# The state-space stages of a fused four-layer kernel: the split of C on three partition blocks, and one product a state instead of three

## The chip, the cores and the metric

The kernel runs on one core of a Trainium2 chip, as one program in one launch. The metric is the device time of that program in microseconds (us). Before the change it was timed three times; the median is 4862.51 us, the lowest run 4848.75 us and the highest 4863.59 us. The profile that this document reads comes from one more execution, which took 4859.55 us.

## The reference, cut to what matters

The reference is four layers, each an attention-like part and a feed-forward part, with a layer norm after each residual sum. The change lies in the attention-like part of the last layer, which is a bidirectional Mamba block: one state-space scan that runs forward over the tokens, and one that runs backward. On 8 batches of 512 tokens the reference computes, for each direction,

```python
dt, Bm, Cm = jnp.split(x_dbl, [DT_RANK, DT_RANK + D_STATE], axis=-1)
dt = jax.nn.softplus(dt @ W_dt.T + b_dt)
A = -jnp.exp(A_log)
def step(h, inp):
    dt_t, u_t, B_t, C_t = inp
    h = h * jnp.exp(dt_t[:, :, None] * A) + (dt_t * u_t)[:, :, None] * B_t[:, None, :]
    y = jnp.einsum('bdn,bn->bd', h, C_t)
    return (h, y)
...
y = ys.transpose(1, 0, 2) + xc * Dp
y = y * jax.nn.silu(z)
return y @ W_out.T
```

There are 256 channels (d) and 16 states (n). So for each state the kernel has to build a decay and an input, scan them along the tokens, multiply the result by that state's row of C, which is the same for all channels, and add the 16 results.

## The kernel before, in words

The kernel is a sequence of stages with a barrier between them. The last layer's two scans are two stages, both made by `mamba_phase`: tag `mf` is the forward direction, `mb` the backward one. Tiles named below carry the tag in the profile: `mfhc` is `hc` of the forward stage.

A stage works on the 8 batches as sequences of 512 tokens. Channels lie on the 128 partitions in two halves (DI = 2), tokens on the free axis, and the 16 states are a loop. Each engine has its own program that walks the same loop, and semaphores hold them together. For state n of sequence b:

- SyncE spreads the row of B from DRAM to all partitions (`bs`, a ring of four), and GpSimd multiplies it with dt times u (`bu`, L1968, a ring of four; it may run four states ahead of the scan).
- ScalarE writes the decay exp(dt A) into two PSUM banks (L2074, two states deep).
- VectorE scans both halves (`hs`, L2004), then multiplies by C (`hc`, L2013). C has to be in PSUM on all partitions for that.
- TensorE spreads C: `spread_c` (L1864) multiplies a one-hot matrix (`sel`, 16 rows) with C and writes bank `c_ps`. There is one `c_ps`, so the spread of state n + 1 waits until `hc` of state n is done. C is wanted in float32 but the products are bf16, so C is split into three bf16 terms in three tiles of 16 rows (`cs[p][0]` to `cs[p][2]`), and three products add up in the bank.
- TensorE then sums `hc` over the states: `collect` (L1869), two float32 products with the identity, each shown as two MATMUL records.

TensorE's order within a state is: the spread of the next state, then `extras`, then `collect`. The extras are the work for the next sequence, dealt out over the states: at state 0 the output projection of the sequence before and the opening of y (L1876, L1882), at states 1, 2 and 4 two convolution taps each (L1831), at 3 and 5 one, at 7 the projection to dt, B and C (L1839), at 9 and 10 the widening of dt (L1848), at 12 and 13 the z projection (L1858). The last sequence of a stage has only state 0's output work and the z projections.

After the first scan of a sequence VectorE runs `gate` (L1990) for the sequence before: it waits for the last `collect` and multiplies y by silu(z). In the backward stage VectorE also adds the output (`add_out`, L1996), and waits for the output projection for that.

The split of C is GpSimd's: `split_c` (L1948 to L1954) has four instructions, each waiting for the one before: the first term, the rest, the second term, the third term. It stands after state 13's `bu`, and after state 15 come the step sizes of the next sequence (L1958, L1960), and then that sequence's first `bu`.

Ahead of the loop a stage has a setup: VectorE writes `sel` (L2016), then ten scaled identities (`diag`, L2019, L2020); TensorE turns these into rows (L1923), VectorE makes the taps (L2023), and then the first sequence's convolution can begin.

Of the kernel before, what the change touches and what calls it, by code (L numbers as in the profile page):

```python
# [7 lines left out]
F32 = mybir.dt.float32  # L8
BF16 = mybir.dt.bfloat16
I32 = mybir.dt.int32  # L10
U32 = mybir.dt.uint32
ALU = mybir.AluOpType
# [4 lines left out]
P = 128  # L17
D = 128
NB = 8
T = 512  # L20
# [12 lines left out]
NS = 16  # L33
# [117 lines left out]
def build(nc, xT_in, w_in, i_in, c_in, m_in, out):  # L151
    ctx = ExitStack()
    with ctx:
        def sb(name, shape, dt=F32, c=ctx):
            return c.enter_context(nc.sbuf_tensor(name, shape, dt))
# [3 lines left out]
        def sems(tag, names):  # L159

            got = [nc.alloc_semaphore(f"{tag}_{n}") for n in names.split()]
            in_use.extend(got)
            return got
# [13 lines left out]
        def W(name):  # L177
            at, rows, cols = W_AT[name]
            return wts[0:rows, at:at + cols]

        def C(name):
            at, rows, cols = C_AT[name]
            return cst[0:rows, at:at + cols]
# [5 lines left out]
        ident = C("ident")  # L189
# [1562 lines left out]
        def mamba_phase(tag, d, back, xnT, y_sum):  # L1752
# [5 lines left out]
                "ys_ready out_done summed a_ready")  # L1758
            RING = 4
            b_loaded = sems(tag, " ".join(f"b_loaded{i}" for i in range(RING)))  # L1760
            rows_stored, rows_seen = sems(tag, "rows_stored rows_seen")
            XR = 2 * NS + DR
            b_rows = [nc.dram_tensor(tag + f"b_rows{i}", [NS, T], F32, kind="Internal") for i in range(2)]
            with ExitStack() as c:
                taps = sb(tag + "taps", [P, DI, KC, P], F32, c)
                diag = sb(tag + "diag", [P, DI, KC + 1, P], F32, c)
                sel = sb(tag + "sel", [NS, NS, P], BF16, c)
                neg_a = sb(tag + "neg_a", [P, DI * NS], F32, c)
                xp = sb(tag + "xp", [P, DI, T], F32, c)
                xc = sb(tag + "xc", [P, DI, T], F32, c)  # L1770
                sz = sb(tag + "sz", [P, DI, T], F32, c)
                xd = [sb(tag + f"xd{i}", [XR, T], F32, c) for i in range(2)]
                c_left = sb(tag + "c_left", [NS, T], F32, c)
                cs = [[sb(tag + f"cs{e}_{i}", [NS, T], BF16, c) for i in range(3)] for e in range(2)]
                pos = sb(tag + "pos", [P, DI, T], F32, c)
                absdt = sb(tag + "absdt", [P, DI, T], F32, c)
                dt = [sb(tag + f"dt{i}", [P, DI, T], F32, c) for i in range(2)]
# [6 lines left out]
                da_ps, c_ps, work, y_ps = bank[0:4], bank[4], bank[5], bank[6:8]  # L1784
# [6 lines left out]
                def sequences(eng, body):  # L1791

                    with eng.Fori(0, NB // 2 - 1) as i:
                        for e in range(2):
                            body(2 * i + e, e, True)
                    for e in range(2):
                        body(NB - 2 + e, e, e == 0)

                with nc.Block() as block:
                    @block.sync  # L1800
                    def _(sp):
                        def store_rows(q, p):

                            sp.wait_ge(x_taken, q + 1)
                            sp.dma_start(b_rows[p].ap(), xd[p][NS:2 * NS, :]).then_inc(rows_stored, 16)

                        def sequence(b, e, more):
                            sp.wait_ge(rows_stored, 16 * b + 16)
                            sp.sem_inc(rows_seen, 1)
                            for n in range(NS):  # L1810
                                sp.wait_ge(bu_ready, b * NS + n + 1)
                                sp.dma_start(bs[n % RING][:, :], b_rows[e].ap()[n:n + 1, :].to_broadcast([P, T])).then_inc(b_loaded[n % RING], 16)
                                if n == 12 and more:
                                    store_rows(b + 1, 1 - e)

                        store_rows(0, 0)
                        sequences(sp, sequence)

                    @block.tensor
                    def _(pe):  # L1820
# [15 lines left out]
                        def project_x(q):  # L1836
                            pe.wait_ge(xc_ready, q + 1)
                            for j in range(DI):
                                mm = pe.matmul(work[0:XR, :], W(d + "wx")[:, j * XR:(j + 1) * XR], xc[:, j, :], start=(j == 0), stop=(j == DI - 1))  # L1839
                            mm.then_inc(x_done, 1)  # L1840

                        def widen_dt(q, p, j):
# [4 lines left out]
                            at, _, _ = W_AT[d + "wdt"]  # L1847
                            pe.matmul(work[:, :], wts[2 * NS:XR, at + j * P:at + (j + 1) * P], xd[p][2 * NS:XR, :], start=True, stop=True).then_inc(dt_done, 1)  # L1848

# [10 lines left out]
                        def spread_c(G, p, n):  # L1860

                            pe.wait_ge(hc_ready, G + 1)
                            for i in range(3):
                                mm = pe.matmul(c_ps[:, :], sel[:, n, :], cs[p][i][:, :], start=(i == 0), stop=(i == 2))  # L1864
                            mm.then_inc(c_done, 1)

                        def collect(G, n):
                            for j in range(DI):
# [53 lines left out]
                        for j in range(DI):  # L1922
                            mm = pe.matmul(da_ps[j][:, :], C("ones"), diag[:, j, 0:KC, :].rearrange("p k c -> p (k c)"), start=True, stop=True)  # L1923
# [19 lines left out]
                    @block.gpsimd  # L1943
                    def _(pool):
                        def split_c(q, p):

                            pool.wait_ge(x_taken, q + 1)
                            pool.tensor_tensor(cs[p][0][:, :], xd[p][0:NS, :], C("ones")[0:NS, 0:1].to_broadcast([NS, T]), ALU.mult).then_inc(splits, 1)  # L1948
                            pool.wait_ge(splits, 3 * q + 1)
                            pool.tensor_tensor(c_left[:, :], xd[p][0:NS, :], cs[p][0][:, :], ALU.subtract).then_inc(splits, 1)  # L1950
                            pool.wait_ge(splits, 3 * q + 2)
                            pool.tensor_tensor(cs[p][1][:, :], c_left[:, :], C("ones")[0:NS, 0:1].to_broadcast([NS, T]), ALU.mult).then_inc(splits, 1)
                            pool.wait_ge(splits, 3 * q + 3)
                            pool.tensor_tensor(cs[p][2][:, :], c_left[:, :], cs[p][1][:, :], ALU.subtract).then_inc(split_ready, 1)  # L1954

                        def step_sizes(q, p):
                            pool.wait_ge(l_ready, q + 1)
                            pool.tensor_tensor(dt[p][:, :, :], pos[:, :, :], absdt[:, :, :], ALU.add).then_inc(dt_ready, 1)  # L1958
                            pool.wait_ge(dt_ready, q + 1)
                            pool.tensor_tensor(dtu[:, :, :], dt[p][:, :, :], xc[:, :, :], ALU.mult).then_inc(dtu_ready, 1)  # L1960

                        def drive(b, n):
                            G = b * NS + n
                            if n == 0:
                                pool.wait_ge(dtu_ready, b + 1)
                            pool.wait_ge(b_loaded[n % RING], 16 * (b * (NS // RING) + n // RING) + 16)
                            pool.wait_ge(scanned, 2 * G + 2)
                            pool.tensor_tensor(bu[n % RING][:, :, :], dtu[:, :, :], bs[n % RING][:, :].unsqueeze(1).to_broadcast([P, DI, T]),  # L1968
                                               ALU.mult).then_inc(bu_ready, 1)

                        def sequence(b, e, more):
                            for n in range(NS):
                                drive(b, n)
                                if n == 13 and more:
                                    split_c(b + 1, 1 - e)
                            if more:
                                step_sizes(b + 1, 1 - e)

                        pool.sem_inc(bu_ready, RING)
                        split_c(0, 0)  # L1980
                        step_sizes(0, 0)
                        sequences(pool, sequence)

                    @block.vector
                    def _(dve):
# [27 lines left out]
                                dve.tensor_tensor(hc[p][:, :, :], hs[p][:, :, :], c_ps[:, :].unsqueeze(1).to_broadcast([P, DI, T]),  # L2013
                                                  ALU.mult).then_inc(hc_ready, 1)

                        dve.tensor_copy(sel[:, :, :], ident[0:NS, 0:NS].unsqueeze(2).to_broadcast([NS, NS, P])).then_inc(setup, 1)  # L2016
                        for j in range(DI):
                            for k in range(KC):
                                dve.tensor_scalar(diag[:, j, k, :], ident, W(d + "wconv")[:, j * KC + k:j * KC + k + 1], None, ALU.mult)  # L2019
# [22 lines left out]
                    def _(act):  # L2042
# [10 lines left out]
                        def take_x(q, p):  # L2053
                            act.wait_ge(x_done, q + 1)
                            act.activation(xd[p][:, :], work[0:XR, :], ACT.Copy).then_inc(x_taken, 1)

# [212 lines left out]
        with ExitStack() as c:  # L2269
            xnT = sb("xnT", [P, NB * T], F32, c)  # L2270
            y_sum = sb("y_sum", [P, NB * T], F32, c)
            tail_phase("t6", plain_work, dest=xnT, scale=W("a3_lnw"), shift=W("a3_lnb"))
            end_phase()
            mamba_phase("mf", "f_", False, xnT, y_sum)
            end_phase()
            mamba_phase("mb", "b_", True, xnT, y_sum)
            end_phase()
            tail_phase("t7", mamba_sum_work(y_sum))
            end_phase()
# [67 lines left out]
```

## Time and profile before

| What | us |
|---|---|
| Median of the three runs | 4862.51 |
| The profiled execution | 4859.55 |
| Its span, first to last instruction | 4857.7 |
| TensorE matmuls busy | 4011.3 (83%) |
| VectorE busy | 3603.6 (74%) |
| ScalarE busy | 2026.1 (42%) |
| GpSimd busy | 1682.9 (35%) |
| C spread, both stages (L1864), x768 | 106.3 + 107.1 |
| Scans, both stages (L2004), x512 | 298.2 + 298.2 |

The execution's own time is 1.85 us above its span. Times in the views are counted from the first instruction. The forward stage's loop of states runs from its first scan at 3419.5 us to the end of its last gate at 3923.0 us, the backward one's from 3969.7 us to 4476.5 us. Busy shares over the whole span say little here, since the other seven parts of the network have limits of their own; views of these two loops do.

### The profile page before, as it was taken

The numbers are of one execution on the slowest core, as the hardware profiler recorded it, in microseconds if no ns is written. First come the engines' busy times: TensorE is split into PE (matmuls) and PEld (weight loads), VectorE is DVE, ScalarE is ACT, GpSimd is POOL, SyncE is SP. The second block draws the span as 40 slices with busy tenths as digits, with TensorE's granted clock in tenths as the row PEclk, the third lists the DMA queues.
The fourth block names the chain that finished last, engine by engine and source line by source line (L and its number), as shares of the span: only waits on it lengthen the run. The fifth ranks groups of instructions, "written<-read, shape, count | busy, mean of one in ns | idle before, by whom it ended". The sixth has DMA issues, their size and how long they took to land. (4 is left out here: it accounts for less than half of the span.)

```text
span 4857.7 us, 67789 instructions
## 1 busy us (share of the span) xinstructions
PE 4011.3 (83%) x20144; PEld 2192.2 (45%) x20144; DVE 3603.6 (74%) x11339; ACT 2026.1 (42%) x4275; POOL 1682.9 (35%) x1642
## 2 busy tenths in 40 slices
PE   7999766999886788878878878754899979997799
PEld 4555322555552365655655656532233323332344
DVE  5777534787434699999999999954798958998211
ACT  2444322343223344444444444432566645664332
POOL 2222000332000144444444444410777747775000
PEclk9999767898567777777878878766899989999899
DMA  2000000000000000000000000000222212221000
GB/s 85 2 2 2 1 0 0 2 2 2 0 0 5 0 1 1 1 1 1 1 1 1 1 1 1 1 0 0 64 70 70 70 35 70 70 68 44 0 6 11
DMA packets 42631, 84.31 MB, mean 17 GB/s; under 512 B 4561, under 2 KB 8657, under 8 KB 42065
## 3 DMA queue, kind: packets, MB, share of 16 engines
q1 hardware_dynamic: 42032, 73.81, 4.9%
q10 hardware_dynamic: 288, 6.73, 0.3%
q8 instruction: 150, 2.46, 0.2%
q14 instruction: 161, 1.31, 0.1%
HBM read 77.90 MB, written 2.62 MB: 17 GB/s over the span
## 5 line engine op out<-in xcount | busy, mean ns | idle before, releaser
L1009 PE MATMUL bank<-a2kT,a2qx 128*128 128x32 f32 (+37 forms) x1024 | 513.0, 654 | 289.5 <-ACT a2ex L1159 289.5
L1280 POOL TENSOR_TENSOR a2ex<-a2ex,a2rest 128x512 f32<-128x512 f32 (+5 forms) x264 | 322.2, 1248 | 805.6 <-ACT a2rest L1170 805.6
L1136 DVE MATCH_REPLACE8 a2rest<-a2top,a2rest 128x40 f32<-128x40 f32 (+49 forms) x1440 | 600.1, 425 | 0.0
L1132 DVE MAX8 a2top<-a2rest 128x8 f32<-128x40 f32 (+49 forms) x1440 | 520.1, 425 | 0.0
L1033 PE MATMUL bank<-a2v,a2et 128*128 128x129 f32 (+10 forms) x2560 | 417.9, 298 | 25.2 <-ACT a2et L1181 25.2
L1009 PEld LDWEIGHTS bank<-a2kT,a2qx 128*128 128x128 f32 x1024 | 245.2, 297 | 422.7 <-issue 306.6
L1181 ACT ACTIVATE a2et<-bank 128x512 f32<-128x512 f32 (+2 forms) x344 | 186.8, 567 | 531.3 <-PE bank L1026 531.0
L1033 PEld LDWEIGHTS bank<-a2v,a2et 128*128 128x128 f32 (+10 forms) x2560 | 337.5, 193 | 101.3 <-ACT a2et L1181 47.5
L1968 POOL TENSOR_TENSOR mbbu<-mbdtu,mbbs 128x1024 f32<-128x1024 f32 x128 | 299.8, 2356 | 128.2 <-DVE mbhs L2004 103.8
L1968 POOL TENSOR_TENSOR mfbu<-mfdtu,mfbs 128x1024 f32<-128x1024 f32 x128 | 299.4, 2353 | 125.7 <-DVE mfhs L2004 104.1
L2004 DVE TENSOR_TENSOR_SCAN mbhs<-bank,mbbu 128x512 f32<-128x512 f32 x256 | 298.2, 1206 | 34.8 <-POOL mbbu L1968 34.8
L2004 DVE TENSOR_TENSOR_SCAN mfhs<-bank,mfbu 128x512 f32<-128x512 f32 x256 | 298.2, 1206 | 34.2 <-POOL mfbu L1968 34.2
L791 ACT ACTIVATE a0et<-bank 128x256 f32<-128x256 f32 (+1 forms) x512 | 160.0, 356 | 248.1 <-PE bank L555 248.1
L686 DVE CUSTOM_DVE_ANT_0 a0seen<-bank,mask 128x256 f32<-128x256 f32 (+3 forms) x512 | 183.5, 389 | 94.1 <-PE bank L548 48.3
L1159 ACT ACTIVATE a2ex<-bank,a2nmax 128x512 f32<-128x512 f32 (+56 forms) x512 | 197.9, 483 | 128.1 <-DVE a2rest L1122 128.1
L2074 ACT ACTIVATE bank<-mbdt,mbneg_a 128x512 f32<-128x512 f32 x256 | 172.7, 687 | 185.4 <-DVE mbhs L2004 184.0
L1869 PE MATMUL bank<-mfhc,cst 128*128 128x512 f32 x512 | 248.3, 607 | 0.7 <-DVE mfhc L2013 0.7
L1869 PE MATMUL bank<-mbhc,cst 128*128 128x512 f32 x512 | 248.0, 607 | 0.7 <-DVE mbhc L2013 0.7
L2074 ACT ACTIVATE bank<-mfdt,mfneg_a 128x512 f32<-128x512 f32 x256 | 172.6, 687 | 173.0 <-DVE mfhs L2004 171.5
L791 ACT ACTIVATE a1et<-bank 128x160 f32<-128x160 f32 (+1 forms) x512 | 131.7, 297 | 200.2 <-PE bank L555 197.4
L1170 ACT ACTIVATE a2rest<-a2rest,a2nmax 128x512 f32<-128x512 f32 (+14 forms) x480 | 208.1, 513 | 6.3 <-DVE a2rest L1136 6.3
L1122 DVE MATCH_REPLACE8 a2rest<-a2top,bank 128x512 f32<-128x512 f32 (+14 forms) x480 | 203.1, 429 | 0.0
(504 smaller groups left out, 8826.4 us busy)
## 6 DMA issues: line engine op xcount, KB each, us to landing
mfbs<-mfb_rows SPq DMA_DIRECT2D x128, 256.0 KB, 3.2
mbbs<-mbb_rows SPq DMA_DIRECT2D x128, 256.0 KB, 3.2
wts<-w_dram ACTq DMA_DIRECT2D x1, 5995.0 KB, 19.5
xT<-xT_dram SPq DMA_DIRECT2D x1, 2048.0 KB, 25.6
out_dram<-t8xn SPq DMA_DIRECT2D x8, 256.0 KB, 2.3
cst<-consts_dram SPq DMA_DIRECT2D x1, 986.0 KB, 19.4
mask<-masks_dram SPq DMA_DIRECT2D x1, 934.0 KB, 21.2
f_wi<-ints_dram ACTq DMA_DIRECT2D x1, 576.0 KB, 4.6
```

The lines of the kernel that those rows point to most:

```text
L791: act.activation(et[h][(NT * u + j) % 3][:, 0:t_cols[j]], src[:, 0:t_cols[j]], ACT.Exp).then_inc(t_taken, 1)
L1009: pe.matmul(s_ps[k][:, at:at + w], qx[X % 2][:, n, :, :].rearrange("p h q -> p (h q)"), kT[X // NG % 2][:, 0:w], start=True, stop=False, s ...
L1033: mm = pe.matmul(av[t // 3][:, t % 3 * (P + 1):(t % 3 + 1) * (P + 1)], et[(ch - 1) % 2][0:w, m * P:(m + 1) * P], v[b % 2][0:w, j, :], star ...
L1122: dve.match_replace(tile_of(rest[p], k, at, i), top[p][:, 0, n, :], score_bank(k, at, i), TAKEN).then_inc(replaced, 1)
L1132: dve.max(top[p][:, r, n, :], tile_of(rest[p], k, at, i)).then_inc(found, 1)
L1136: dve.match_replace(left, top[p][:, r, n, :], left, TAKEN).then_inc(replaced if r < ROUNDS - 1 else taken, 1)
L1170: e = act.activation(left, left, ACT.Exp, bias=nmax[p][:, n:n + 1])
L1280: pool.tensor_tensor(ex[X % 2][:, at], ex[X % 2][:, at], rest[X % 2][:, at], ALU.subtract).then_inc(kept, 1)
L1869: mm = pe.matmul(y_ps[j][:, :], ident, hc[n % 2][:, j, :], start=False, stop=(n == NS - 1), skip_group_check=True)
L1968: pool.tensor_tensor(bu[n % RING][:, :, :], dtu[:, :, :], bs[n % RING][:, :].unsqueeze(1).to_broadcast([P, DI, T]), ALU.mult).then_inc(bu_ ...
L2004: dve.tensor_tensor_scan(run(hs[p][:, j, :]), run(da_ps[2 * p + j][:, :]), run(bu[n % RING][:, j, :]), 0.0, ALU.mult, ALU.add).then_inc(sc ...
L2074: act.activation(da_ps[2 * (n % 2) + j][:, :], dt[e][:, j, :], ACT.Exp, scale=neg_a[:, j * NS + n:j * NS + n + 1]).then_inc(da_ready, 1)
```

## The change

The three bf16 terms of C no longer lie in three tiles of 16 rows, but in one tile `cs[p]` of 80 rows, at rows 0 to 15, 32 to 47 and 64 to 79. `sel` has 80 rows as well, with the one-hot matrix written three times at the same rows and zero between. One product over 80 rows then gives the sum of the three terms, so `spread_c` has one MATMUL instead of three. GpSimd's four split instructions write at the new rows (with `c_left` at rows 32 to 47), and GpSimd waits for the last of them. VectorE's setup clears both `cs` tiles and `sel`, waits for that on a new semaphore `chain`, and writes the one-hot matrix three times instead of once. GpSimd waits for the setup ahead of its first split.

```diff
+            C_TERMS = [slice(32 * i, 32 * i + NS) for i in range(3)]
-                sel = sb(tag + "sel", [NS, NS, P], BF16, c)
+                sel = sb(tag + "sel", [C_TERMS[-1].stop, NS, P], BF16, c)
-                c_left = sb(tag + "c_left", [NS, T], F32, c)
-                cs = [[sb(tag + f"cs{e}_{i}", [NS, T], BF16, c) for i in range(3)] for e in range(2)]
+                c_left = sb(tag + "c_left", [C_TERMS[1].stop, T], F32, c)
+                cs = [sb(tag + f"cs{e}", [C_TERMS[-1].stop, T], BF16, c) for e in range(2)]
...
                             pe.wait_ge(hc_ready, G + 1)
-                            for i in range(3):
-                                mm = pe.matmul(c_ps[:, :], sel[:, n, :], cs[p][i][:, :], start=(i == 0), stop=(i == 2))
-                            mm.then_inc(c_done, 1)
+                            pe.matmul(c_ps[:, :], sel[:, n, :], cs[p][:, :], start=True, stop=True).then_inc(c_done, 1)
...
-                            pool.tensor_tensor(cs[p][2][:, :], c_left[:, :], cs[p][1][:, :], ALU.subtract).then_inc(split_ready, 1)
+                            pool.tensor_tensor(cs[p][C_TERMS[2], :], c_left[C_TERMS[1], :], cs[p][C_TERMS[1], :], ALU.subtract).then_inc(split_ready, 1)
+                            pool.wait_ge(split_ready, q + 1)
...
                         pool.sem_inc(bu_ready, RING)
+                        pool.wait_ge(setup, 1)
                         split_c(0, 0)
...
-                        dve.tensor_copy(sel[:, :, :], ident[0:NS, 0:NS].unsqueeze(2).to_broadcast([NS, NS, P])).then_inc(setup, 1)
+                        for e in range(2):
+                            dve.memset(cs[e][:, :], 0.0)
+                        dve.memset(sel[:, :, :], 0.0).then_inc(chain, 1)
+                        dve.wait_ge(chain, 1)
+                        for rows in C_TERMS:
+                            s = dve.tensor_copy(sel[rows, :, :], ident[rows, rows].unsqueeze(2).to_broadcast([NS, NS, P]))
+                        s.then_inc(setup, 1)
```

## Rows read from the trace of the kernel before

**Rows 1.** Windows: length; busy us of PE, PEld, DVE, ACT, POOL; granted clock; DMA.
```profile
3419.50:3923.00 503.50, 463.44 (x1153) 160.43 (x1153) 453.62 (x400) 296.73 (x396) 359.75 (x169) 0.97 0.21 65
3969.70:4476.50 506.80, 466.67 (x1154) 161.72 (x1155) 457.81 (x407) 293.02 (x389) 360.19 (x170) 0.97 0.21 65
3737.90:3799.70 61.80, 58.03 (x148) 20.18 (x148) 56.65 (x50) 39.05 (x53) 46.54 (x23) 1.00 0.23 69
```

**Rows 2.** VectorE's waits in the two loops: us in total, times, longest.
```profile
DVE mfhc L2013 <- PE bank L1864: 40.3, 36, 4.4
...
DVE mfys L1990 <- PE bank L1869: 6.3, 8, 2.1
...
DVE mbhc L2013 <- PE bank L1864: 26.6, 34, 2.2
DVE y_sum L1996 <- PE bank L1876: 12.4, 7, 3.1
```

**Rows 3.** Groups of the forward loop: busy us, mean ns, idle before.
```profile
L1869 PE MATMUL bank<-mfhc,cst 128*128 128x512 f32 x512 | 248.3, 607 | 0.7 <-DVE mfhc L2013 0.7
...
L2013 DVE TENSOR_TENSOR mfhc<-mfhs,bank 128x1024 f32<-128x1024 f32 x128 | 156.2, 1220 | 43.5 <-PE bank L1864 40.3
L1864 PE MATMUL bank<-mfcs,mfsel 16*128 16x512 bf16 x381 | 104.9, 381 | 44.9 <-DVE mfhc L2013 44.3
```

**Rows 4.** Timeline of VectorE, one sequence at full clock: start, length, idle before.
```profile
3743.70 2.33 DVE L2004 TENSOR_TENSOR_SCAN mfhs<-bank,mfbu 128x512 f32<-128x512 f32 x2
3747.29 1.22 DVE L2013 TENSOR_TENSOR mfhc<-mfhs,bank 128x1024 f32<-128x1024 f32 x1 [1.26 <-PE bank L1864]
...
3751.66 1.22 DVE L2013 TENSOR_TENSOR mfhc<-mfhs,bank 128x1024 f32<-128x1024 f32 x1 [0.91 <-PE bank L1864]
...
3774.67 1.22 DVE L2013 TENSOR_TENSOR mfhc<-mfhs,bank 128x1024 f32<-128x1024 f32 x1 [0.20 <-PE bank L1864]
...
3782.81 2.33 DVE L2004 TENSOR_TENSOR_SCAN mfhs<-bank,mfbu 128x512 f32<-128x512 f32 x2
...
3786.32 2.33 DVE L2004 TENSOR_TENSOR_SCAN mfhs<-bank,mfbu 128x512 f32<-128x512 f32 x2
```

**Rows 5.** Timeline of TensorE in that sequence, a state with two taps.
```profile
3746.43 0.82 PE L1864 MATMUL bank<-mfcs,mfsel 16*128 16x512 bf16 x3
3747.18 1.98 PE L1831 MATMUL bank<-xnT,mftaps 128*128 x4
...
3750.81 0.81 PE L1864 MATMUL bank<-mfcs,mfsel 16*128 16x512 bf16 x3
```

**Rows 6.** Group of one-row bf16 products earlier in the kernel.
```profile
L567 PE MATMUL bank<-a0zero x16: 376/376/376, 60.5 to 505.2; 1*128 1x512 bf16 x16
```

**Rows 7.** Setup of the backward stage, timeline of VectorE and TensorE.
```profile
3926.56 1.22 DVE L2016 CAST mbsel<-cst 16x2048 bf16<-16x2048 f32 x1 [3.60 <-PEq L167]
...
3929.79 3.78 PE L1923 MATMUL bank<-mbdiag,cst 128*128 128x512 f32 x4 [4.79 <-DVE mbdiag L2020]
```

**Rows 8.** VectorE's memsets of an earlier stage: ns min/median/max.
```profile
L756 DVE MEMSET a1nmax<- x2: 485/485/485, 849.3 to 849.9; 128x512 f32 x2
```

**Rows 9.** Around one gate: TensorE, VectorE, then windows (columns as in rows 1).
```profile
3675.36 1.46 PE L1864 MATMUL bank<-mfcs,mfsel 16*128 16x512 bf16 x3 [2.51 <-DVE mfhc L2013]
...
3685.42 1.22 DVE L2013 TENSOR_TENSOR mfhc<-mfhs,bank 128x1024 f32<-128x1024 f32 x1 [4.37 <-PE bank L1864]
...
3674.90:3681.60 6.70, 6.24 (x9) 2.47 (x10) 6.12 (x6) 2.31 (x4) 5.98 (x4) 0.50 0.44 112
...
3872.00:3909.00 37.00, 29.90 (x78) 9.60 (x77) 35.81 (x31) 13.83 (x20) 21.49 (x10) 1.00 0.13 43
```

**Rows 10.** GpSimd's last split, its next first bu, and the scan that needs it.
```profile
3782.52 1.15 POOL L1954 TENSOR_TENSOR mfcs<-mfc_left,mfcs 16x512 bf16<-16x512 f32 x1
...
3793.12 2.35 POOL L1968 TENSOR_TENSOR mfbu<-mfdtu,mfbs 128x1024 f32<-128x1024 f32 x1
...
3796.82 2.33 DVE L2004 TENSOR_TENSOR_SCAN mfhs<-bank,mfbu 128x512 f32<-128x512 f32 x2
```

More of the change, by code:

```diff
@@ L1760, in mamba_phase @@
             b_loaded = sems(tag, " ".join(f"b_loaded{i}" for i in range(RING)))
-            rows_stored, rows_seen = sems(tag, "rows_stored rows_seen")
+            rows_stored, rows_seen, chain = sems(tag, "rows_stored rows_seen chain")
             XR = 2 * NS + DR
+            C_TERMS = [slice(32 * i, 32 * i + NS) for i in range(3)]
             b_rows = [nc.dram_tensor(tag + f"b_rows{i}", [NS, T], F32, kind="Internal") for i in range(2)]
@@ L1947, in split_c @@
                             pool.wait_ge(x_taken, q + 1)
-                            pool.tensor_tensor(cs[p][0][:, :], xd[p][0:NS, :], C("ones")[0:NS, 0:1].to_broadcast([NS, T]), ALU.mult).then_inc(splits, 1)
+                            pool.tensor_tensor(cs[p][C_TERMS[0], :], xd[p][0:NS, :], C("ones")[0:NS, 0:1].to_broadcast([NS, T]), ALU.mult).then_inc(splits, 1)
                             pool.wait_ge(splits, 3 * q + 1)
-                            pool.tensor_tensor(c_left[:, :], xd[p][0:NS, :], cs[p][0][:, :], ALU.subtract).then_inc(splits, 1)
+                            pool.tensor_tensor(c_left[C_TERMS[1], :], xd[p][0:NS, :], cs[p][C_TERMS[0], :], ALU.subtract).then_inc(splits, 1)
                             pool.wait_ge(splits, 3 * q + 2)
-                            pool.tensor_tensor(cs[p][1][:, :], c_left[:, :], C("ones")[0:NS, 0:1].to_broadcast([NS, T]), ALU.mult).then_inc(splits, 1)
+                            pool.tensor_tensor(cs[p][C_TERMS[1], :], c_left[C_TERMS[1], :], C("ones")[C_TERMS[1], 0:1].to_broadcast([NS, T]), ALU.mult).then_inc(splits, 1)
                             pool.wait_ge(splits, 3 * q + 3)
-                            pool.tensor_tensor(cs[p][2][:, :], c_left[:, :], cs[p][1][:, :], ALU.subtract).then_inc(split_ready, 1)
+                            pool.tensor_tensor(cs[p][C_TERMS[2], :], c_left[C_TERMS[1], :], cs[p][C_TERMS[1], :], ALU.subtract).then_inc(split_ready, 1)
+                            pool.wait_ge(split_ready, q + 1)
                         def step_sizes(q, p):
```

## The prediction, made before the result was known

> **What bounds the kernel now.** Only the two state-space loops and their setups run changed code, so I read those by windows first. In each loop TensorE and VectorE are both nearly full: of the forward loop's 503.5 us TensorE is busy 463.4 and VectorE 453.6, while ScalarE has 296.7 and GpSimd 359.8 [rows 1]. Two full engines that hand work to each other need the waits. VectorE's waits inside the forward loop are for TensorE alone: 40.3 us for the spread of C ahead of `hc`, and 6.3 us at the gates, of which 2.1 us is the last one, so 0.60 us at each of the other seven. In the backward loop the sum is alike (26.6 us for the spread, 12.4 us for the output projection; the eight gates repeat the forward ones) [rows 2]. No wait there names GpSimd or ScalarE.
>
> The timeline of one sequence shows where the 40.3 us lie. A state without a wait takes VectorE 3.51 us (from the scan at 3782.81 to the one at 3786.32). The `hc` at 3747.29, state 2, waits 1.26 us, behind state 0's output work; the next, behind two taps, waits 0.91 us, and this repeats twice (three such waits in a sequence: states 3, 4 and 6); state 9, behind the projection to dt, B and C, waits 0.20 us [rows 4]. So TensorE is the bound in the states with extras, and VectorE in the others. TensorE's own timeline says the same: with two taps it goes from spread to spread in 4.38 us (3746.43 to 3750.81), of which the spread holds it 0.75 us and the eight float32 records 3.63 us [rows 5]; 4.38 less 3.51 is the wait of about 0.9 us.
>
> **The spread.** Three products take 0.82 us to their end, and hold TensorE 0.75 us [rows 5]; one record is 0.38 us long [rows 3]. So two products fewer take off 0.82 − 0.38 = 0.44, or about 0.43 us for both end and occupancy. No bf16 product with 80 rows and 512 columns stands in the trace. One with a single row takes 0.376 us [rows 6] against 0.381 us with 16 rows, and float32 with all 128 rows takes 0.607 us a record [rows 3]. The 80-row product is thus bounded by 0.38 us below and, if rows cost what the float32 records show, 0.61 us above, that is a gain of 0.43 to 0.21 us. I take 0.43, since a factor of 16 in rows moved nothing.
>
> In a sequence at full clock this gives:
> - State 2: two spreads lie between the `hc` of state 0 and that of state 2, so 1.26 − 0.86 = 0.40 us is left; gain 0.86.
> - States 3 and 4: 0.91 − 0.43 = 0.48 us left; gain 0.43 each.
> - State 6: the state before has one tap and just keeps step today, so it hands on 0.43 us of slack; 0.91 − 0.86 = 0.05 us left; gain 0.86.
> - State 9: 0.20 us goes. The gate: 0.60 − 0.43 = 0.17 us left; gain 0.43.
>
> Together 3.21 us of 4.8. In states without extras VectorE is the bound and nothing is gained. Seven sequences of a stage have these extras, the last only state 0's work and the final gate: 0.86 + 0.43 = 1.29. A stage gains 7 × 3.21 + 1.29 = 23.8 us. In the backward stage part of state 2's wait is taken as the wait for the output projection, but the chain on TensorE is the same, so I count the same: 47.5 us for both. With the upper bound for the product (0.21 us gained) it is about half, 23 us.
>
> What is late next in the gaining states is still TensorE, then VectorE at 3.51 us a state. **GpSimd** is nearer than its busy share says: after the split and the step sizes it ends the next sequence's first `bu` at 3793.12 + 2.35 = 3795.47, and the scan begins at 3796.82 [rows 10], so 1.35 us is spare. The states ahead of that point take no less time than today, so the margin stays, but for the new wait: behind it on GpSimd are the `bu` of state 14 and all that follows. An in-order engine waiting for its own last instruction loses below 0.2 us (the split's own waits fit between instructions of 1.03 to 1.15 us), and the margin covers that. GpSimd's wait for the setup ahead of its first split is over long before C is there: nothing. The other end of each of these is the spare time used up, told below as a rival.
>
> **The setup.** VectorE starts each stage with `sel`, TensorE's first product waits for VectorE (4.79 us idle), and nothing covers it [rows 7]. Added are two copies of the kind that takes 1.22 us [rows 7]: 2.44 us; two memsets of 512 elements, which in float32 take 0.485 us each [rows 8]: 0.97 us; one of 2048 elements, by the same row four times as long: 1.94 us; and a wait for itself, 0 to 0.3 us, taken as 0.1. That is 5.4 us a stage, 10.8 us in all. If bf16 elements went at half that price, memsets and copies would be 1.46 + 2.44 = 3.9 us a stage; with the row's price and the whole 0.3 us of wait it is 5.65: 8 to 11 us in all. I take the row's price, the only one that a memset shows. The Trainium skill, page "VectorE: DVE Perf Modes", section "Zero memsets can be issued as uint32 (trn2)", says that a memset takes one cycle per element whatever its type, which is against the half price; by it the setup stays at 5.4 us, by the half price the whole would be 3 us better. No memset of bf16 stands in the trace.
>
> **The sum.** 4859.55 − 47.5 + 10.8 = 4822.9 us for the profiled execution. That execution lies 3 us under the median of the runs shown, so the median should come out at 4826 us. The half-clock stretches (next) I leave as many as they are.
>
> **Rivals.**
>
> The clock. The granted clock means 0.97 over a loop [rows 1], so about 6% of it, 30 us, is at the lower level, 1.2 GHz. One such stretch follows a gate at which TensorE sat idle for 2.51 us: the window from 3674.9 to 3681.6 is at 0.50, and the `hc` behind it waits 4.37 us instead of 1.26, so it costs 3.1 us [rows 9]. The change takes work from TensorE in every state (0.43 of 3.51 us), so it could fall to the lower level more often. Against that, in the last sequence TensorE is busy for 29.9 of 37.0 us, with no extras, and holds 1.00 [rows 9]; with the shorter spread a plain state there is down to about two thirds busy (four records at the 0.45 us that eight show in 3.63, and 0.38, of 3.51 us [rows 3 to 5]). If each of the 16 sequences got one stretch more, 16 × 3.1 = 50 us would outweigh the 36.7 gained: 4876 us, slower. It decides from twelve added stretches. The rule behind this in the Trainium skill is on the page "TensorE: Matmul & The Clock Gate", section "What's actually happening": the throttled state is the default, and activity releases it. The row at the gate agrees; whether a shorter spread is too little activity no row here tells. Chance 0.12.
>
> GpSimd's split. At rows 32 and 64 the four instructions might be slower. Should each take the 2.35 us of the big products instead of 1.15 [rows 10], the first `bu` is late by 4 × 1.2 − 1.35 = 3.4 us in 14 sequences, 48 us: 4874 us. It decides from 1 us each. Nothing in the trace speaks for it. Chance 0.04.
>
> The product is no shorter: an 80-row product that holds TensorE 0.75 us gains nothing, and the setup stays: 4873 us. The one-row and 16-row records speak against it [rows 3, 6]. Chance 0.04.
>
> Half the gain. Another wait takes over (ScalarE's decays, the B rows, or a dearer product as bounded above): 24 us instead of 47.5, so 4849 us. That no wait of VectorE names another engine [rows 2] speaks against it; the full VectorE, for which small delays count at once, for it. Chance 0.12.
>
> More than forecast. If the gates' idle time falls so that the half-clock stretches vanish, up to 20 of the 30 us at half clock a loop (the rest is at its start) go, some three stretches of 3.1 us each: 19 us more over both loops, 4807 us. The 2.51 us idle is VectorE's gate and `hc`, which the change doesn't touch, so I give it 0.10. The forecast has the remaining 0.58.
>
> **How the numbers follow.** Something over 0.3% (14.6 us, what the measurement can tell) is gained in the forecast, in the better case, in half of the half-gain case and in a mild form of the clock's case: 0.58 + 0.10 + 0.06 + 0.03 = 0.77. Within 0.3%: the other half, 0.06, most of the clock's case, 0.06, and 0.01 of the rest: 0.13. Slower: 0.10, from the clock's worst, the split and the product. The range goes from the better case, 4806, to 4860, between the half gain and the cases that lose; about 0.15 lies above and 0.03 below.
>
> **What would show it.** Right: the spread's line has 128 records a stage of about 0.38 us; the waits of `hc` in a full-clock sequence are near 0.40, 0.48, 0.48 and 0.05 us, and the gate's 0.17; a full-clock sequence takes 61.8 − 3.2 = 58.6 us; the setup, from `sel`'s first instruction to TensorE's first product, is 5.4 us longer. Wrong: a scan that waits for `bu` at state 0 (GpSimd), a granted clock under 0.95 over a loop or stretches at 0.50 in plain states (clock), a spread record well over 0.4 us (rows), or `hc` waits that stay at 0.9 us.

## The result, and the profile after

The changed kernel takes 4786.15 us (median of three runs, 4786.04 to 4793.06). Over all the runs on both sides the ratio to the time before is 0.9856, with a 95% interval of 0.9826 to 0.9886; the two medians alone give 0.9843. So it is faster, by about twice what was forecast: the median lies 76 us under the earlier one instead of 37, and 20 us below the low end of the range. The profiled execution took 4793.06 us, 66.5 us less than the profiled execution before.

The windows of both loops and of one sequence at full clock, changed kernel (columns as in rows 1):

```profile
3422.10:3890.90 468.80, 390.56 (x900) 153.61 (x900) 453.56 (x400) 297.11 (x396) 359.99 (x169) 0.97 0.23 70
3941.20:4410.00 468.80, 386.36 (x900) 151.29 (x900) 457.70 (x407) 293.35 (x389) 360.25 (x169) 0.98 0.23 70
3600.40:3658.00 57.60, 49.05 (x117) 19.37 (x116) 56.66 (x51) 39.17 (x53) 46.38 (x23) 1.00 0.25 74
```

Against [rows 1] the forward loop went from 503.5 to 468.8 us and the backward one from 506.8 (506.4 from first scan to last gate) to 468.8. VectorE has the same work to do in both (453.6 us in the forward loop, before and after) and is now busy for 97% of it. TensorE gave up 72.9 us of busy time there to save 34.7: most of what it lost was not in the way. The sequence at full clock went from 61.8 to 57.6 us. The granted clock still means 0.97 and 0.98.

VectorE's waits in the two loops, the answers to [rows 2]:

```profile
DVE mfhs L2005 <- POOL mfbu L1968: 33.9, 1, 33.9
DVE mfhc L2014 <- PE bank L1864: 9.3, 20, 1.9
DVE mfys L1991 <- PE bank L1868: 2.1, 1, 2.1
...
DVE mbhc L2014 <- PE bank L1864: 2.1, 5, 0.9
DVE y_sum L1997 <- PE bank L1875: 1.4, 1, 1.4
```

The first line is the one wait for the stage's first `bu`, ahead of the loop. In the forward loop the waits for the spread fell from 40.3 to 9.3 us and those at the gates from 6.3 to 2.1, together 35.2 us, and the loop gained 34.7. What is left at the gates is the last gate alone, with the 2.1 us that it had before.

The same states as in [rows 4] and [rows 5], timeline of VectorE (`hc` of states 2, 3 and 4) and then of TensorE in the changed kernel:

```profile
3608.80 1.22 DVE L2014 TENSOR_TENSOR mfhc<-mfhs,bank 128x1024 f32<-128x1024 f32 x1 [0.19 <-PE bank L1864]
...
3612.46 1.22 DVE L2014 TENSOR_TENSOR mfhc<-mfhs,bank 128x1024 f32<-128x1024 f32 x1 [0.19 <-PE bank L1864]
...
3616.06 1.22 DVE L2014 TENSOR_TENSOR mfhc<-mfhs,bank 128x1024 f32<-128x1024 f32 x1
```

```profile
3608.29 0.38 PE L1864 MATMUL bank<-mfcs,mfsel 80*128 80x512 bf16 x1
3608.51 1.88 PE L1832 MATMUL bank<-xnT,mftaps 128*128 x4
3610.23 1.88 PE L1868 MATMUL bank<-mfhc,cst 128*128 128x512 f32 x4
3611.94 0.38 PE L1864 MATMUL bank<-mfcs,mfsel 80*128 80x512 bf16 x1
```

The spread's group in the forward loop, the answer to the last line of [rows 3], has one record a state instead of three:

```profile
L1864 PE MATMUL bank<-mfcs,mfsel 80*128 80x512 bf16 x127 | 49.7, 392 | 79.8 <-DVE mfhc L2014 79.1
```

The 80-row record is 0.38 us long at full clock (392 ns over both levels), as forecast. But a state with two taps now goes from spread to spread in 3.65 us (3608.29 to 3611.94), where it took 4.38: 0.73 us less, and not the 0.43 that the record lengths gave. Forecast was 4.38 − 0.43 = 3.95. This 0.30 us is what the experiments had to explain.

### The profile page after: what moved, and what is told of

Its sections match the earlier page's. It is cut to its first block and busy times, and to the rows that moved or that the text cites. A ratio compares the mean times of both kernels' runs of the same rounds, so it can differ in the third digit from the quotient of the medians.

```text
span 4791.3 us, 66791 instructions
## 1 busy us (share of the span) xinstructions
PE 3855.7 (80%) x19632; PEld 2174.3 (45%) x19632; DVE 3610.4 (75%) x11349; ACT 2025.0 (42%) x4275; POOL 1682.4 (35%) x1642
```

## The experiments

**Theory and rival.** The three products of before had 16 rows each, and stood between float32 products with 128 rows. Theory A: not the number of products is dear, but each turn from products with 128 rows to one with few rows and back. It costs about 0.3 us, which 80 rows don't pay. The rival, B: each of the two products that went held TensorE longer than its record shows (0.73 / 2 = 0.36 us instead of 0.21), and rows matter nothing. Both give the 3.65 us of the changed kernel; they part when only the rows or only the number of products is changed. What made me look there is the trace of TensorE's weight loads. In the kernel before, round the spread at the end of [rows 5] (in brackets: how long the loads stood idle):

```profile
3749.86 0.19 PEld L1869 LDWEIGHTS bank<-mfhc,cst 128*128 128x128 f32 x1 [0.24 <-issue]
...
3750.81 0.32 PEld L1864 LDWEIGHTS bank<-mfcs,mfsel 16*128 16x128 bf16 x3 [0.76 <-issue]
```

and at the same place in the changed kernel:

```profile
3611.09 0.19 PEld L1868 LDWEIGHTS bank<-mfhc,cst 128*128 128x128 f32 x1 [0.24 <-issue]
3611.52 0.10 PEld L1864 LDWEIGHTS bank<-mfcs,mfsel 80*128 80x128 bf16 x1 [0.24 <-issue]
```

After, the weights of the spread are loaded 0.42 us ahead of their product (3611.52 against 3611.94), while the float32 product before it still runs. Before, the load starts at 3750.81, at the same moment as its product: nothing was loaded ahead, after 0.76 us without a load.

**One product of 16 rows** (the first term alone, NS = 16; the rest of the changed kernel as it is). This kernel and the next three were timed once each.

```diff
-pe.matmul(c_ps[:, :], sel[:, n, :], cs[p][:, :], start=True, stop=True).then_inc(c_done, 1)
+pe.matmul(c_ps[:, :], sel[0:NS, n, :], cs[p][0:NS, :], start=True, stop=True).then_inc(c_done, 1)
```

> The changed kernel with the one product over rows 0 to 15 alone (the first bf16 term of C; the other two are left out). Theory A: beyond the two products saved, the change gained about 0.3 us a state because the weights of an 80-row product are loaded while a 128-row product still runs, and those of a 16-row product are not, nor the 128-row ones behind it. Then the one 16-row product holds TensorE longer than the 80-row one: a two-tap state takes 3.95 us from spread to spread (changed kernel 3.65, kernel before 4.38), hc waits of 0.4 to 0.5 us are back, and the forward loop takes about 480 us instead of 468.8. Rival B: the extra 0.3 us belonged to the second and third product or to adding up in a bank; then a two-tap state takes 3.65 us here too and the loop 469 us.

Measured: 4811.55 us, loops 478.6 and 477.5 us. TensorE's timeline, and behind it its weight loads:

```profile
3671.67 0.38 PE L1864 MATMUL bank<-mfcs,mfsel 16*128 16x512 bf16 x1
3671.98 1.98 PE L1832 MATMUL bank<-xnT,mftaps 128*128 x4
3673.80 1.88 PE L1868 MATMUL bank<-mfhc,cst 128*128 128x512 f32 x4
3675.61 0.38 PE L1864 MATMUL bank<-mfcs,mfsel 16*128 16x512 bf16 x1
```

```profile
3674.66 0.19 PEld L1868 LDWEIGHTS bank<-mfhc,cst 128*128 128x128 f32 x1 [0.24 <-issue]
3675.61 0.09 PEld L1864 LDWEIGHTS bank<-mfcs,mfsel 16*128 16x128 bf16 x1 [0.76 <-issue]
```

One product as in the changed kernel, of the same 0.38 us, and yet 3.94 us from spread to spread. The missing 0.29 us lies at three places: ahead of the spread (1.81 us from the start of `collect`'s records to the spread, 1.71 in the changed kernel), behind it (0.31 to the next record, 0.22), and between the first and the second record behind it (0.53 and 0.43; the four records of the taps take 1.82 us and 1.72). The load is late by the same 0.76 us idle as in the kernel before. B falls. This kernel is also the change as I had priced it, and it does what I had priced; VectorE's timeline of that sequence:

```profile
3672.09 1.22 DVE L2014 TENSOR_TENSOR mfhc<-mfhs,bank 128x1024 f32<-128x1024 f32 x1 [0.39 <-PE bank L1864]
3676.04 1.22 DVE L2014 TENSOR_TENSOR mfhc<-mfhs,bank 128x1024 f32<-128x1024 f32 x1 [0.48 <-PE bank L1864]
3680.03 1.22 DVE L2014 TENSOR_TENSOR mfhc<-mfhs,bank 128x1024 f32<-128x1024 f32 x1 [0.53 <-PE bank L1864]
```

0.39, 0.48 and 0.53 us stand where 0.40, 0.48 and 0.48 were forecast, the sequence takes 58.7 us (forecast 58.6), and the forward loop 478.6 (503.5 − 23.8 = 479.7). Read at the forward loops, the two products are worth 503.5 − 478.6 = 24.9 us and the rows 478.6 − 468.8 = 9.8 us. That split is rougher than the one at the state: after the loop's start the clock is at 0.50 for 20.5 us in this kernel and for 17.1 us in each of the other two.

**One product of 48 rows, and one of 65** (two of the three terms; the same line with 0:48 and 0:65, the second with one row of the third term), to find where the cost ends.

> The changed kernel with the one product over rows 0 to 47 (two of the three terms of C; the third is left out). Theory A with the border at 32 rows: as the changed kernel, 3.65 us a two-tap state, forward loop 469 us. Theory A with a border above 48 rows: as the 16-row product, 3.95 us and 480 us. Rival B: 3.65 us and 469 us.

> The changed kernel with the one product over rows 0 to 64 (two terms of C and one row of the third; the rest is left out). Theory A with a border at 64 rows, and rival B: 3.65 us a two-tap state, forward loop 469 us. Theory A with a cost that falls with the rows: between 3.65 and 3.95 us, near 3.7 us, forward loop 471 us.

Measured: 4805.69 us with loops of 478.7 and 478.8 us, and 4769.49 us with loops of 465.4 and 468.7. TensorE's timeline with 48 rows:

```profile
3668.75 0.39 PE L1864 MATMUL bank<-mfcs,mfsel 48*128 48x512 bf16 x1
...
3672.69 0.39 PE L1864 MATMUL bank<-mfcs,mfsel 48*128 48x512 bf16 x1
```

and with 65:

```profile
3644.01 0.38 PE L1864 MATMUL bank<-mfcs,mfsel 65*128 65x512 bf16 x1
...
3647.66 0.38 PE L1864 MATMUL bank<-mfcs,mfsel 65*128 65x512 bf16 x1
```

3.94 us with 48 rows is the 16-row kernel, 3.65 us with 65 rows is the 80-row one. The border lies between. It is a step and not a slope: three times as many rows cost nothing, 17 more gain 0.29 us. Of the 65-row kernel's lower total, a part lies outside the change: its forward stage begins 18 us earlier, at 3357.0 us against 3375.5, behind seven unchanged parts; that is how far two executions of the same instructions stand apart here, and why I compare loops. Of the forward loop's 3.4 us against the changed kernel, the granted clock has some: after the loop's start it was at 0.50 for 6.8 us here, and for 17.1 in the changed kernel.

**Three products of 80 rows** (the same product three times, so that C comes out tripled).

```diff
-pe.matmul(c_ps[:, :], sel[:, n, :], cs[p][:, :], start=True, stop=True).then_inc(c_done, 1)
+for i in range(3):
+    mm = pe.matmul(c_ps[:, :], sel[:, n, :], cs[p][:, :], start=(i == 0), stop=(i == 2))
+mm.then_inc(c_done, 1)
```

> The changed kernel with the 80-row product issued three times a state and added up (the spread then gives three times C). Theory A: only the two products at 0.215 us come back, 0.43 us, so a two-tap state takes 4.08 us, and the forward loop about 487 us, well under the 503.5 us of the kernel before. Rival B: the whole 0.73 us comes back, 4.38 us a two-tap state, forward loop 503 us.

Measured: 4850.52 us, loops 493.4 and 493.8.

```profile
3502.13 0.81 PE L1865 MATMUL bank<-mfcs,mfsel 80*128 80x512 bf16 x3
3502.78 1.88 PE L1832 MATMUL bank<-xnT,mftaps 128*128 128x512 f32 x4
3504.50 1.88 PE L1870 MATMUL bank<-mfhc,cst 128*128 128x512 f32 x4
3506.21 0.81 PE L1865 MATMUL bank<-mfcs,mfsel 80*128 80x512 bf16 x3
```

In this timeline the state takes 4.08 us: the changed kernel's 3.65 and 0.43 for two products more, to the hundredth; and 0.30 under the kernel before, which has the same number of products. So a product more costs the 0.21 us that I had priced, and the rest of the 0.73 us is the turn. It is paid once a state and not once for each small product: with three products 16 rows cost 0.30 us more than 80, with one product 0.29. The forward loop is 6.4 us longer than I expected by A: behind six of its seven inner gates the clock stood at 0.50 for a while (23.9 us in all, after the loop's start), and the wait of state 2 was 2.5 us or more there. With both experiments the two causes are told apart at the state: 0.43 for two products, 0.30 for the turn.

**The changed kernel once more**, beside the three that follow.

> The changed kernel once more, as the base of the next three runs on the same chip. Theory A says nothing of it beyond what its profile showed: 4786 to 4793 us, the loops 468.8 us each if the same number of half-clock stretches falls in them, the setup 7.5 us from VectorE's first instruction to TensorE's first product. Stages whose code is the same in all kernels have differed by up to 14 us from one execution to the next, so the total may lie anywhere from 4770 to 4800 us.

Measured: 4788.75 us (median; 4785.07 to 4793.19), ratio to before 0.9855 (0.9836 to 0.9875). The forward loop took 468.7 us again, with the same 17.1 us at 0.50 after its start. The backward one took 472.5 us with 20.5 us at 0.50, where the first execution had 468.7 with 6.8. So some 3.8 us of the 37.7 that the backward loop gained in the first execution go with the clock, and not with the change.

**The setup moved behind the first taps.** The clearing and the three copies go behind the scaled identities and the taps; TensorE waits for them only ahead of its first spread, and GpSimd ahead of its first split.

```diff
+                        pe.wait_ge(setup, 1 + 2 * DI)
...
-                        for rows in C_TERMS:
-                            s = dve.tensor_copy(sel[rows, :, :], ident[rows, rows].unsqueeze(2).to_broadcast([NS, NS, P]))
-                        s.then_inc(setup, 1)
...
+                        for rows in C_TERMS:
+                            s = dve.tensor_copy(sel[rows, :, :], ident[rows, rows].unsqueeze(2).to_broadcast([NS, NS, P]))
+                        s.then_inc(setup, 1)
```

> The changed kernel with the clearing of cs and sel and the three one-hot copies moved behind the taps and neg_a in VectorE's setup, where VectorE is idle for some 34 us. If the setup lies on the path as the prediction said, TensorE's first product comes 5.4 us earlier in each stage (about 2.1 us behind VectorE's first instruction, instead of 7.5 us; kernel before: 3.2 us), and the kernel is 10.8 us faster than the changed one. If something else sets the start of the loop (ScalarE's table loads, the decays), nothing is gained.

Measured: 4789.39 us (4779.47 to 4797.20), ratio to before 0.9865 (0.9843 to 0.9886): no difference from the changed kernel that could be told. Yet the step that was moved did go: from VectorE's first instruction to TensorE's first product it is 2.10 us and not 7.47. The first scan came only 3.4 us earlier (43.2 us after the stage's first instruction, against 46.6). Windows of the forward stage's start, which begins at 3370.45:

```profile
3376.50:3381.70 5.20, 3.98 (x5) 1.85 (x6) 4.99 (x8) 0.00 (x0) 0.00 (x0) 0.50 0.01 2
3381.70:3388.00 6.30, 5.38 (x12) 1.82 (x10) 1.36 (x2) 0.73 (x2) 0.00 (x0) 1.00 0.00 0
```

and of the changed kernel's, which begins at 3375.47:

```profile
3385.00:3386.50 1.50, 1.50 (x3) 0.14 (x1) 0.00 (x0) 0.00 (x0) 0.00 (x0) 0.50 0.00 0
3386.50:3393.00 6.50, 4.28 (x10) 1.74 (x10) 1.38 (x3) 0.69 (x1) 0.00 (x0) 0.99 0.00 1
```

The clock comes to its upper level 11.3 us after the stage's first instruction in the one and 11.2 in the other, though TensorE's first product starts 5.4 us earlier in the first. So the earlier products run at 1.2 GHz for longer: the eight records of the first convolution take 5.67 us (from 3377.72) instead of 3.69 (from 3388.10), and 2 of the 5.4 us go there. The remaining 3.4 us a stage, some 7 us, is less than the 18 us between the lowest and the highest run of this kernel.

**The same cure at another place.** In the MoE stage eight one-hot products of 8 rows a round (L1510), the first two of them together, stand between float32 products of 128 rows. If A holds, rows of zeros make them cheaper: the tile and the one-hot matrix are given 80 rows and cleared once.

```diff
-            pickTb = sb("moe_pickTb", [E, T], BF16, c)
-            sel = sb("moe_sel", [E, E, P], BF16, c)
+            pickTb = sb("moe_pickTb", [80, T], BF16, c)
+            sel = sb("moe_sel", [80, E, P], BF16, c)
...
+                dve.memset(pickTb[:, :], 0.0).then_inc(sel_ready, 1)
+                dve.memset(sel[:, :, :], 0.0).then_inc(sel_ready, 1)
```

> The changed kernel, and in the mixture-of-experts stage the 8-row one-hot products (L1510) are widened to 80 rows with zeros below. There an 8-row bf16 product alternates with a 128-row float32 one, and VectorE waits 93 us for the 8-row one. Theory A: the turn from one row count to the other costs there as well; the distance from one expert to the next, 2.54 us at half clock, of which 2.13 us are streaming (0.43 + 2 x 0.855), falls to about 2.15 us, and the stage of 241 us loses 15 to 25 us. Rival: the cost belongs to the state-space loop alone (its banks, its order); then the stage keeps its 241 us.

Measured: 4771.14 us (4765.11 to 4774.54), ratio to before 0.9824 (0.9804 to 0.9844); the median is 17.6 us under that of the changed kernel run beside it, and the MoE stage takes 248.3 us instead of 271.3 from its first instruction to the next stage's (the 241 us of the expectation leave out the stage's first 31 us). TensorE's timeline there at full clock in the changed kernel:

```profile
693.78 0.38 PE L1510 MATMUL bank<-moe_pickTb,moe_sel 8*128 8x512 bf16 x1
694.09 1.13 PE L1513 MATMUL bank<-moe_xm,wts 128*128 128x512 f32 x2
695.15 0.39 PE L1510 MATMUL bank<-moe_pickTb,moe_sel 8*128 8x512 bf16 x1
```

and with 80 rows:

```profile
682.17 0.38 PE L1513 MATMUL bank<-moe_pickTb,moe_sel 80*128 80x512 bf16 x1
682.39 1.02 PE L1516 MATMUL bank<-moe_xm,wts 128*128 128x512 f32 x2
683.25 0.38 PE L1513 MATMUL bank<-moe_pickTb,moe_sel 80*128 80x512 bf16 x1
```

The step from one to the next takes 1.08 us instead of 1.37: 0.29 us, in another stage and with other neighbours. At the lower level it goes from 2.54 us (686.32 to 688.86 in the changed kernel) to 2.13, where 2.15 was forecast. A round has five such steps, since its first two products stand together and the step to the third waits for VectorE. So 40 steps give 40 × 0.29 = 11.6 us if all are at the upper level and 40 × 0.41 = 16.4 us if all are at the lower, by this estimate. The medians of the product's records say where the rest of the 23 us may come from:

```profile
L1510 PE MATMUL bank<-moe_pickTb,moe_sel x64: 385/602/629, 589.2 to 831.4; 8*128 8x512 bf16 x64
```

in the changed kernel, and with 80 rows

```profile
L1513 PE MATMUL bank<-moe_pickTb,moe_sel x64: 379/380/634, 590.2 to 808.2; 80*128 80x512 bf16 x64
```

By the records' lengths 27 of the 64 products run at the upper level in the changed kernel, and 40 with 80 rows (medians 0.60 and 0.38 us). How much the clock alone can do here, the 65-row kernel shows: its code of this stage is the changed kernel's, 36 of its products ran at the upper level, and the stage took 261.8 us instead of 271.3. So by the estimate the turn has some 12 to 16 of the 23 us, and whether the wider products brought the clock up earlier or it came up earlier by chance is not shown.

**Both of these together.**

> Both edits together: the gains add, 25 to 36 us under the changed kernel, about 4755 us.

Measured: 4765.15 us (4762.63 to 4767.22), ratio to before 0.9808 (0.9788 to 0.9827). This is the lowest median, 93 us under the kernel before run beside it (4858.60), 23.6 under the changed kernel run beside it. Some 10 us of what was expected are missing. That the moved setup gives anything on top of the wider products is not shown, since the runs of the two kernels overlap.

## Why the prediction was wrong

**What failed** is above all one term, the spread: 47.5 us forecast over both loops, 34.7 + 37.7 = 72.4 us measured. I sized it by record lengths, 0.82 − 0.38, and wrote that two products fewer take off 0.43 us "for both end and occupancy". The length of a record doesn't contain the turn. Its three parts lie ahead of the record, behind it and one record later, and in a timeline that groups records they hide in the neighbours. They could have been read in [rows 5] all the same: 4.38 us for a state of eight float32 records and three spreads, where float32 records without a turn are spaced 0.43 us apart (1.72 for four in the changed kernel; in the kernel before the weight loads of `collect` start 0.43 us apart too, from 3748.57 to 3749.86 us for four). Eight of them are 3.44 us and three spreads 0.64; 4.38 − 4.08 = 0.30 us belonged to no record. I divided the 3.63 us by eight, took 0.45 for the spacing, and the 0.02 us too many in each was part of the turn.

For the same reason the bounds were none. I let the 80-row product cost between 0.38 and 0.61 us, which bounds the gain by 0.43 us from above. A gain beyond the removed records was not in the range, and the case for "more than forecast" hung on the clock instead.

**The size of it.** The forecast for the profiled execution was 4822.9 us, and it took 4793.06: 29.8 us less. The forward loop gained 34.7 us instead of 23.8 (10.9), the backward one 37.7 (13.9, of which 3.8 are the clock's), the two setups cost 4.0 and 3.5 us up to the first scan instead of 5.4 each (3.3); 1.6 us lie in parts that didn't change. The other 10 us of the miss at the median come from how the profiled executions stand to their medians: 3 us under it before, 7 us over it after. If all seven sequences with extras ran at full clock, 7 × (61.8 − 57.6 − 3.2) = 7.0 us of the forward loop's 10.9 would be theirs; the last sequence went from 60.0 to 57.2 us, 1.5 more than the 1.29 that I gave it. The remaining 2.4 us I put down to the stretches at 0.50, which don't fall in the same sequences in both.

**What each step came to:**

- Where the waits lie, and that TensorE is the bound in states with extras and VectorE in the others: right. After the change VectorE waits 0.19 us at states 2 and 3 at full clock and 0.14 at state 4 (its scan ends at 3615.92, its `hc` starts at 3616.06). Elsewhere in the sequence it doesn't wait for TensorE, and VectorE's 3.51 us a state is the bound.
- The residual waits 0.40 us at state 2, 0.48 at states 3 and 4 and 0.17 at the gate: wrong for the changed kernel (0.19, 0.19, 0.14 and none), right for the 16-row product. The arithmetic of who waits for whom held, with the wrong term put in.
- The last gate: wrong. I let it gain 0.43 us in each stage, and it still waits 2.1 us. In the last state of a stage no spread stands ahead of `collect`, so there was nothing to shorten.
- The backward stage like the forward one: right but for the clock (468.8 and 468.8 us; 468.7 and 472.5 in the second execution).
- The setup: too dear, 4.24 us instead of 5.4 from its first instruction to TensorE's first product. Timeline of VectorE and TensorE, the answer to [rows 7]:

```profile
3894.51 0.55 DVE L2018 MEMSET mbcs<- 80x256 uint32 x2 [3.69 <-PEq L167]
3895.22 0.91 DVE L2019 MEMSET mbsel<- 80x1024 uint32 x1 [0.16 <-issue]
3896.17 3.67 DVE L2022 CAST mbsel<-cst 16x2048 bf16<-16x2048 f32 x3
3901.98 3.71 PE L1922 MATMUL bank<-mbdiag,cst 128*128 128x512 f32 x4 [9.12 <-DVE mbdiag L2027]
```

The copies cost 1.22 us each, as forecast. The memsets ran as uint32 over half as many elements, 0.55 and 0.91 us instead of 0.97 and 1.94. That is the half price which I had weighed and not taken. The prediction says that no memset of bf16 stands in the trace, and this was wrong: `a0zero`, the one-row bf16 tile of 512 elements in [rows 6], is cleared in the kernel before as 256 uint32, in 0.27 us where 512 float32 elements take 0.485.

```profile
L757 DVE MEMSET a0zero<- x1: 272/272/272, 29.3 to 29.3; 1x256 uint32 x1
```

The Trainium skill, page "VectorE: DVE Perf Modes", section "Zero memsets can be issued as uint32 (trn2)", gives both halves: a cycle for each element whatever its type, and zeros of a 2-byte type written 4 bytes at a time as half the elements. I had put the first half against the half price and passed over the second. The trace agrees with both: 1024 uint32 elements in 0.91 us, 512 of float32 in 0.485 [rows 8].

- GpSimd's split: right. Timeline of the changed kernel, the answer to [rows 10]:

```profile
3641.06 1.15 POOL L1953 TENSOR_TENSOR mfcs<-mfc_left,mfcs 16x512 bf16<-16x512 f32 x1
3642.38 4.67 POOL L1968 TENSOR_TENSOR mfbu<-mfdtu,mfbs 128x1024 f32<-128x1024 f32 x2 [0.17 <-POOL mfcs L1953]
...
3652.08 9.29 POOL L1968 TENSOR_TENSOR mfbu<-mfdtu,mfbs 128x1024 f32<-128x1024 f32 x4 [0.27 <-POOL mfdtu L1960]
```

The instructions at the new rows take the 1.15 us of before, the new wait costs 0.17 us, and the first `bu` ends 2.35 us behind 3652.08, 1.3 us ahead of the scan that needs it at 3655.74.

- The rivals: the mean clock didn't fall (0.97 and 0.98, though TensorE is busy 83% of the forward loop and not 92%). Two of the five stretches at 0.50 after the forward loop's start did come at a new place, in TensorE's state 9 (from 3519.8 and 3693.9 us), where before all stood right behind a gate; no `hc` waited for TensorE there, so they cost nothing. The product is as short as forecast, no other engine took over the waits. "More than forecast" had the right sign and, at 4807 us for the whole, not the right cause.

**What the turn may be.** The rows show a step between 48 and 65 rows, of 0.29 us. In the Trainium skill, on the page "TensorEngine Tiling (Array Packing)", section "Available Configurations", the array's row modes are 128, 64 and 32 rows, so that 16 and 48 rows fit a smaller mode and 65 and 80 only the full one. The Trainium skill says in that page's section "Key Properties": "Mode switching requires drain: Changing tiling mode (not just tile) drains the TensorE". The border, and the weight load that starts only with its product at 16 rows and ahead of it at 80, agree with that. That the hardware puts a product of few rows into a smaller mode by itself is my reading of it; the runs show the border and the price, not the mechanism, nor whether the late weight load is the cause of the cost or only goes with it.

## What to carry to other kernels

Price a small product by the distance from its neighbour's start to the starts of the next two neighbours, not by its record: in this kernel, at full clock, a bf16 product of 48 rows or fewer between float32 products of 128 rows cost 0.29 us more than one of 65 or 80 rows, though the records of all are 0.38 us long. Look in the trace for weight loads that start with their product and not ahead of it; where zeros can fill the rows to 65 or more, the product comes out as short and the turn is gone, as the second place, the MoE stage, showed (1.08 us a step instead of 1.37). And before an edit in a stage's setup is counted as time, look at which clock the work behind it runs.

## What the runs showed of the hardware

- A product with 16 or with 48 rows costs the same, one with 65 or with 80 the same, and the step between is 0.29 us a turn there and back (3.94 and 3.65 us a state). It was the same 0.29 us in a stage with other neighbours and 8 rows (1.37 and 1.08 us); at the lower clock it was 0.41 us there (2.54 and 2.13 us).
- The cost of the turn falls in three like parts, about 0.10 us each: ahead of the small product, behind it, and between the first and the second record after it (0.53, 0.31 and 0.53 us between starts where 65 or 80 rows have 0.43, 0.22 and 0.43).
- An earlier first product didn't bring an earlier clock: in the forward stage the upper level came 11.2 us after the first instruction with TensorE's first product 7.5 us into the stage, and 11.3 us with it 2.1 us into it. In the backward stage of the kernel before it came after 14.6 us, with the first product at 3.2.
- A memset of zeros over bf16 ran as uint32 over half as many elements (0.27 us for 512 of bf16, 0.91 us for 2048; 0.485 us for 512 of float32).
- The unchanged parts of the kernel moved the start of the forward stage by up to 28 us between executions (3357.0 us in the 65-row kernel, 3385.1 us with three products of 80 rows), more than this change's setup or the moved setup is worth; loops and stages compared by their own windows agreed to some tenths of a us where the clock did.
